# Split products for the second group, and the first group's queries, keys and values in one run

## The edit

Group 1 leaves `WHOLE`, so its four products take the split way. The high and low parts of chunks 0 and 1 are made ahead of group 1's queries instead of ahead of group 2's, VectorE gets the steps `nx_split:1` and `att_lo:1`, and group 0's queries, keys and values stand directly one behind the other on TensorE, with the warm steps behind them. The lists of all four engines have some other steps of the first layer in another place; their later parts are the same.

```diff
-WHOLE = [0, 1]
+WHOLE = [0]
...
-HI_ACT, LO_DVE = ([*range(FUSE, UP), QK, VO] + [c for c in SPLITS if c >= UP and c not in to] for to in (HI_POOL, LO_POOL))
+HI_ACT, LO_DVE = ([QK, VO, *range(FUSE, UP)] + [c for c in SPLITS if c >= UP and c not in to] for to in (HI_POOL, LO_POOL))
...
     "pool":
-        "root1:0 x_plus_bo:0 root1:1 x_plus_bo:1 root1:2 probs0:0 x_plus_bo:2 probs1:0 root1:3 split_hi:4 split_hi:5 "
-        "probs0:1 probs1:1 root2:0 split_hi:6 x1_plus_b2:0 probs0:2 split_hi:7 root2:1 probs1:2 split_hi:8 split_hi:9 "
...
+        "root1:0 x_plus_bo:0 root1:1 x_plus_bo:1 root1:2 probs0:0 probs1:0 root1:3 split_hi:4 split_hi:5 split_hi:6 "
+        "split_hi:7 probs0:1 probs1:1 split_hi:8 root2:0 x1_plus_b2:0 probs0:2 x_plus_bo:2 split_hi:9 root2:1 probs1:2 "
...
     "act":
-        "nxT:0 q:0 edges:0 k:0 edges:1 nxT:1 exps0:0 q:1 k:1 exps1:0 split_hi:2 split_hi:3 nxT:2 split_hi:0 split_hi:1 "
-        "probT_act0:0 probT_act1:0 exps0:1 att:0 exps1:1 q:2 k:2 probT_act0:1 probT_act1:1 exps0:2 att:1 n2T:0 nxT:3 "
...
+        "nxT:0 split_hi:0 edges:0 q:0 split_hi:1 k:0 edges:1 nxT:1 exps0:0 q:1 exps1:0 k:1 split_hi:2 split_hi:3 nxT:2 "
+        "probT_act0:0 probT_act1:0 exps0:1 att:0 q:2 exps1:1 k:2 probT_act0:1 probT_act1:1 exps0:2 att:1 n2T:0 nxT:3 "
...
     "dve":
-        "stats1:0 apply1:0 edge_bias:0 masks:0 stats1:1 apply1:1 peaks0:0 peaks1:0 stats1:2 v:0 shares0:0 edge_bias:1 "
-        "apply1:2 stats1:3 shares1:0 split_lo:2 split_lo:3 v:1 nx_split:2 probT_dve0:0 peaks0:1 probT_dve1:0 split_lo:0 "
-        "peaks1:1 split_lo:1 shares0:1 split_lo:4 shares1:1 x1:0 probT_dve0:1 apply1:3 peaks0:2 probT_dve1:1 apply2:0 "
...
+        "stats1:0 apply1:0 split_lo:0 edge_bias:0 stats1:1 v:0 apply1:1 peaks0:0 nx_split:1 stats1:2 peaks1:0 apply1:2 "
+        "split_lo:1 shares0:0 edge_bias:1 shares1:0 stats1:3 split_lo:2 split_lo:3 nx_split:2 probT_dve0:0 peaks0:1 "
+        "probT_dve1:0 v:1 peaks1:1 split_lo:4 split_lo:5 shares0:1 x1:0 shares1:1 probT_dve0:1 peaks0:2 apply1:3 "
+        "probT_dve1:1 apply2:0 peaks1:2 att_lo:1 n2_split:0 nx_split:3 shares0:2 x1:1 split_lo:6 v:2 v:3 probT_dve0:2 "
...
     "pe":
-        "warm:0 warm:2 nx_turned:0 q:0 warm:1 k:0 warm:3 scores:0 v:0 nx_turned:1 q:1 warm:4 k:1 fuse:0 nx_turned:2 "
-        "fuse:1 v:1 probs_turned0:0 scores:1 probs_turned1:0 attend:0 q:2 wo:0 k:2 probs_turned0:1 scores:2 "
-        "probs_turned1:1 v:2 attend:1 n2_turned:0 nx_turned:3 wo:1 up0:0 q:3 k:3 probs_turned0:2 up1:0 v:3 up2:0 "
...
+        "warm:0 warm:2 nx_turned:0 q:0 k:0 v:0 scores:0 nx_turned:1 warm:1 warm:3 warm:4 q:1 k:1 fuse:0 fuse:1 "
+        "nx_turned:2 scores:1 probs_turned0:0 v:1 probs_turned1:0 attend:0 q:2 wo:0 k:2 probs_turned0:1 scores:2 "
+        "probs_turned1:1 v:2 attend:1 n2_turned:0 nx_turned:3 wo:1 up0:0 q:3 v:3 probs_turned0:2 up1:0 k:3 up2:0 "
```

## The computation

```python
nx = _ln(x, ln1_g, ln1_b)
q = (nx @ wq + bq).reshape(b, s, H, HD).transpose(0, 2, 1, 3)
k = (nx @ wk + bk).reshape(b, s, H, HD).transpose(0, 2, 1, 3)
v = (nx @ wv + bv).reshape(b, s, H, HD).transpose(0, 2, 1, 3)
scores = jnp.einsum('bhqd,bhkd->bhqk', q, k) / np.sqrt(HD) + bias
attn = jax.nn.softmax(scores, axis=-1)
out = jnp.einsum('bhqk,bhkd->bhqd', attn, v)
x1 = residual + (out @ wo + bo)
n2 = _ln(x1, ln2_g, ln2_b)
mlp = jax.nn.gelu(n2 @ w1 + b1, approximate=False) @ w2 + b2
return x1 + mlp
```

## Baseline

| | |
|---|---|
| Median of 3 runs | 256.21 us (256.19 to 259.16) |
| The profiled execution's own time | 256.13 us |
| Its span, slowest core | 254.3 us |
| TensorE busy | 238.0 us, 94% |
| VectorE busy | 196.8 us, 77% |
| ScalarE busy | 153.2 us, 60% |
| GpSimd busy | 130.7 us, 51% |
| Granted TensorE clock, all cores | 0.988 to 0.994 |

### One profiled run, no edit

How to read it: one execution, slowest core, us unless ns; L and a number is a source line. 1 busy time by engine, 2 the same in 40 slices (tenths; PEclk the granted TensorE clock), 3 DMA queues, 4 the chain that set the end, 5 groups by cost and what they waited for, 6 DMA issues and landing times.

```text
span 254.3 us, 5319 instructions; the slowest of 8 cores (253.4 to 254.3 us)
## 1 busy us (share of the span) xinstructions
PE 238.0 (94%) x1968; PEld 221.6 (87%) x1968; DVE 196.8 (77%) x559; ACT 153.2 (60%) x407; POOL 130.7 (51%) x160
## 2 busy tenths in 40 slices
PE   7898978899999999999999999999999999999971
PEld 7787767699999989999999999789899998799970
DVE  1168797999998687996798767978877756797585
ACT  2258988793586797759955568473462356434420
POOL 2234637459522254690462999878855460025511
PEclk9999999999999999999999999999999999999996
DMA  5889930000050000200000700000000000000211
GB/s 128 216 259 231 325 151 0 3 0 4 0 169 0 3 0 4 82 4 0 0 3 1 250 0 0 4 0 0 3 0 0 3 0 3 0 3 3 82 41 41
DMA packets 6889, 12.81 MB, mean 50 GB/s; under 512 B 592, under 2 KB 4688, under 8 KB 6736
## 3 DMA queue, kind: packets, MB, share of 16 engines
q1 hardware_dynamic: 6864, 12.48, 16.1%
HBM read 11.43 MB, written 1.05 MB: 49 GB/s over the span
## 4 chain that ended last, share of the span: by engine, by line
PE 63%; ACT 15%; DVE 10%; POOL 8%; issue 3%; DVEq 0%; POOLq 0%; ACTq 0%
PE bank L1179 14%; PE bank L1181 13%; PE bank L1180 13%; PE bank L1173 10%; ACT prob L666 6%; PE bank L1516 4%; PE bank L1168 3%; PE bank L1286 2%; POOL X L547 2%; POOL X L549 2%; DVE hid_lo L833 1%; POOL maskT L582 1%; POOL rstd L514 1%; ACT xT_full L627 1%; ACT L688 1%
## 5 line engine op out<-in xcount | busy, mean ns | idle before, releaser
L510 POOL TENSOR_SCALAR var<-mv 128x2 f32<-128x2 f32 x16 | 3.8, 236 | 53.5 <-DVE mv L821 47.3
L538 POOL TENSOR_TENSOR prob<-prob,share_e 128x1024 f32<-128x1024 f32 x8 | 17.0, 2129 | 22.0 <-DVE share_e L933 22.0
L666 ACT ACTIVATE prob<-prob,shift_e 128x128 f32<-128x128 f32 x64 | 24.8, 393 | 0.4 <-DVE shift_e L924 0.3
L688 ACT ACTIVATE hid_lo_full<-bank,cols 128x256 f32<-128x256 f32 x32 | 13.4, 470 | 12.9 <-PE bank L1181 12.8
L735 ACT ACTIVATE X<-X,offset,rstd 128x256 f32<-128x256 f32 x28 | 15.3, 595 | 8.9 <-POOL offset L518 8.9
L817 DVE BATCH_NORM_STATS2 stats<-X 128x6 f32<-128x256 f32 x44 | 16.5, 418 | 5.0 <-DMA cols<-in_cols 4.4
L1179 PE MATMUL bank<-xT_hi,w_lo 128*128 128x256 f32 x64 | 18.8, 294 | 0.1
L1179 PE MATMUL bank<-n2T_hi,w_lo 128*128 128x256 f32 x64 | 18.7, 292 | 0.2
L1179 PE MATMUL bank<-w_hi,hid_lo 128*128 128x256 f32 x64 | 18.5, 290 | 0.0
L1181 PE MATMUL bank<-w_hi,hid_hi 128*128 128x256 f32 x64 | 18.0, 282 | 0.0
L1180 PE MATMUL bank<-w_lo,hid_hi 128*128 128x256 f32 x64 | 18.0, 281 | 0.0
(11 more groups left out here) (182 smaller groups left out, 925.9 us busy)
## 6 DMA issues: line engine op xcount, KB each, us to landing
w_lo_full<-in_w SPq DMA_DIRECT2D x11, 512.0 KB, 5.8
first_raw<-in_w SPq DMA_DIRECT2D x2, 512.0 KB, 5.5
w_hi_full<-in_w SPq DMA_DIRECT2D x2, 512.0 KB, 5.9
rows<-in_rows SPq DMA_DIRECT2D x1, 1024.0 KB, 6.0
out_rows<-X SPq DMA_DIRECT2D x3, 256.0 KB, 2.2
X<-in_x SPq DMA_DIRECT2D x2, 256.0 KB, 4.5
X<-in_x SPq DMA_DIRECT2D x1, 512.0 KB, 4.9
adj_in<-in_adjT SPq DMA_DIRECT2D x1, 512.0 KB, 4.3
```

Of the source, the lines that this page charges most:

```text
L538: pool.tensor_tensor(p_, p_, share.unsqueeze(2).broadcast_to([P, HEADS, P]), ALU.mult).then_inc(ev["prob"], 1)
L666: last = act.activation(p_, p_, ACT.Exp, bias=shift[:, h:h + 1], scale=-1.0, accum_out=total[:, h:h + 1])
L688: last = act.activation(hid_of(g, p)[0][:, j, :], bank[6][:, j * TOK:(j + 1) * TOK], ACT.Gelu, bias=col("b1", 2 * p + j))
```

## Measured

The kernel now needs 6.2% more time.

| | before | after |
|---|---|---|
| Median | 256.20 us | 272.74 us (272.67 to 272.87) |
| Span of the slowest core | 254.3 us | 270.9 us |
| TensorE busy | 238.0 us | 255.0 us |
| VectorE busy | 196.8 us | 196.2 us |
| ScalarE busy | 153.2 us | 154.4 us |

The ratio is 1.0617, with a 95% interval of 1.0541 to 1.0694: the kernel became 6.2% slower. Every core of every execution is affected alike.

The account below looks back on a forecast made before the run. TensorE, busy 94% of the span, was taken to bound the kernel. Savings of 1.2 + 0.3 = 1.5 us at most, taken as 1.2 us for VectorE's extra work, gave 255.0 us, range 253.0 to 256.9 us.

Parts of the forecast that it names:

- the second group turned about 1.4 us earlier: First 43 us: group 0's keys and values directly follow its queries; group 1's queries start about 0.3 us before 20.21 us.
- The size of the saving on TensorE: Group 1's four products, split instead of whole: 1.42 instead of 1.73 us each, 1.2 us less on TensorE.
- What VectorE gives back: VectorE, 7.75 us busy of 8 between 42 and 50 us, passes on some of its extra 1.8 us.
- The strongest way to the other side: From 35 to 50 us VectorE sets the pace: its 1.8 us outweigh TensorE's 1.2 us saved; about 256.8 us.

## Looking back

### Why the prediction was wrong

**The main cause.** The granted TensorE clock fell from 1.00 (2.4 GHz) to 0.81 between 13.5 and 14 us on all eight cores and came back at about 173.5 us. It fell because the first group's whole float32 products (queries, keys, values) now ran directly one behind the other, without the matmuls of the identity that stood between them. With four such matmuls moved back between queries and keys, and all else of the change kept, the kernel took 256.53 us instead of 272.74 us, and every core of ten executions had a mean clock above 0.98. So 16.2 us of the change are the clock's, and 256.53 - 255.95 = 0.6 us (0.2 to 1.1 us) are all the rest.

**The step that failed** is the one that gave the direct run of the first group's products no price: the prediction used it only to have the second group turned about 1.4 us earlier, and took every duration of its sum at the clock of the trace before. It doesn't mention the matmuls of the identity that the change takes out from between these products, nor the clock. The busy share gives no hint of them, as TensorE is busy for the whole of 12 to 14 us with and without them. Their data is what counts: with eight of them back between the products the kernel took 257.62 us and no pair of cores fell; with the same number, shape and place of matmuls, but real activations and real weights as operands, all pairs fell and it took 274.15 us. The second of these kernels ran on another chip than the first, where the kernel before stayed at 0.988 or above in all seven executions.

**What makes it certain** is settled only in part. The clock falls in cores 0 and 1, 2 and 3, 4 and 5, or 6 and 7 together, so the counts are in pairs of cores over all executions. With only TensorE's order of the first group changed in the kernel before, 9 of 44 pairs fell; in the changed kernel all 16 did. With the weights' parts cut later, on another chip, 16 of 24 still fell, and with the values moved behind the scores 10 of 20. Each of these moves the odds, and only the identity matmuls brought them to none. A row of whole products alone isn't the rule either: with the four identity matmuls between queries and keys, keys and values still ran directly one behind the other and no pair fell, and in the kernel before two whole products in a row at 22.91 us left the clock at 1.00. What else separates 9 of 44 from all, and why the row at 9.6 us is the one that counts, is open.

The Trainium skill's page TensorE: Matmul & The Clock Gate (Seeing it yourself) names a peak-current limit that takes a die's clock to 13/16, which is 0.8125, once three of its cores run dense matmuls, and says that operands of all zeros or all ones don't trip it. The level agrees with the 0.81 here, and the dependence on data agrees in kind with the two kernels that differed only in what the matmuls between the products multiply. Two things differ, and there the measurement decides: pairs of cores fell alone, not whole dies (in the kernel before with only TensorE's order changed, 271.5 to 273.1 us beside 252.8 to 255.0 us on the others of the chip), and the clock returned after 160 us while TensorE was busy 68.61 us of 70 and stayed so. The kernel before is as dense, with TensorE busy 178.46 us of the 180 from 60 to 240 us, and the clock stays at 1.00, so density alone isn't the trigger.

**The size of the saving on TensorE** was about right. Four products were to go from 1.73 to 1.42 us each, 1.2 us in all, with 0.3 us more from an earlier start of the second group's queries. With the clock up these started at 20.02 us instead of 20.21 us, and TensorE was 2.2 us ahead at 65 us, somewhat more than the 1.5 us of the sum. Of this only 0.3 us was left at 129 us, and the cores' spans became 0.2 us shorter on average (253.53 against 253.75 us), where 1.2 us were forecast.

**What VectorE gives back** was placed wrongly. The prediction held that VectorE's 1.8 us of new work would eat some of the gain between 42 and 50 us. With the clock up nothing was lost there: TensorE was 1.5 us ahead at 48 us (48.14 against 49.66 us). The lead went at 118 us, in one new wait of 1.82 us for VectorE, whose three steps ahead of it took 1.41, 1.50 and 1.65 us instead of 0.69, 0.42 and 0.69 us. GpSimd, whose list had been put in another order, was at work beside each of them, where in the kernel before it had finished at 114.33 us, ahead of them; there a cast of the same shape beside GpSimd, at 113.20 us, took 1.41 us too. The Trainium skill's page SBUF — State Buffer (SBUF: two separate sides) says that VectorE, in some of its operations, and GpSimd take a shared pair of ports as an exclusive lock for the whole instruction, and that the other one waits. The stretched steps agree with it, but no run tested them.

**The strongest way to the other side** was named as VectorE's pace from 35 to 50 us, at 256.8 us. It has no part in the 16 us. That the kernel with the clock up took 256.53 us, near this figure, is chance: VectorE took the lead back at 118 us and not there, and the average span of a core didn't become longer. Most of the 0.6 us lies in what the time of an execution has above the span of its longest core, 2.2 us on average against 1.8 us in the kernel before, and its cause is open.

### What to carry to other kernels

Look at the granted clock of a core before any other row when a reordering of equal work moves the time by several per cent, and compare it in the microsecond where the two traces part: here the clock fell 7 us ahead of the first split product and over 250 us ahead of the end. Matmuls that only keep TensorE busy can be more than fillers; in this kernel one step of four identity matmuls between the first two whole float32 products was worth 16.2 us. And a lead of 2 us early in a chain of four engines is only kept if no later wait takes it: 1.8 us of it went in one wait at 118 us.

### What the runs showed of the hardware that was not expected

- The fall comes with a delay. With the values moved behind the scores TensorE stood still from 12.84 us, and the clock of that core fell between 13.5 and 14 us.
- It lasts about as long wherever it is seen: 13.8 to 173.5 us on one core of the changed kernel, 13.8 to 173.2 us on one with the values moved, 14.4 to 177.4 us on one with real data in the matmuls between the products.
- It comes in pairs of cores, 0 and 1, 2 and 3, 4 and 5, 6 and 7, in all executions here in which it came.
- At a clock of 0.81 the passes of a split product went from 0.118 to 0.135 us, by 14%, and two whole products in a row, the same two at either clock, from 26.93 - 23.37 = 3.56 us (four identity matmuls back between queries and keys) to 28.07 - 23.87 = 4.20 us (the changed kernel), by 18%; the whole stretch of 160 us cost 16.2 us. A duration that followed the granted clock alone, 1.00 against 0.81, would grow by 23%.
